# Four local edits in a mixed convolution and attention kernel: order of maxima and products, rounded filter blocks, two fillers, and a sum over rows moved to TensorE

## The diff under test

The four products of the second half of layer 1 (`own_product`, 128x1024 each) are placed between the maxima and the steps of the softmax instead of ahead of them, and the sum for `dc_bias` comes after them. One fp32r mask matmul of 512 columns replaces four of 128 in each bank of layer 1 scores. Filter blocks 2 to 24 are computed as three fp32r matmuls (high x high, high x low, low x high) instead of one fp32 matmul; POOL splits the kernels ahead of it, DVE the tokens, and `u4` holds its columns in the order (position, image). Layer 0 gets two filler matmuls. The out rows of layer 3 are summed by 16 matmuls of 32 columns against `fold_rows` instead of 16 transposes and four reductions on DVE, and the last of 32 divisions is on DVE instead of POOL. Two fillers ahead of the layer 1 transposes are replaced by one of half the width.

```diff
 SCORE0_BANKS, MAX0_FIRST = (0, 1, 2, 3, 5, 6, 7, 4), (0, 2, 4, 5, 7)
 STU_STEPS = [range(a, b) for a, b in ((0, 1), (1, 2), (2, 8), (8, 11), (11, 16))]
+ROUNDED = range(2, 25)
 SPECTRA_BANKS = (4, 5, 6, 7, 0, 3, 1, 2)
...
 DVE_GATES, POOL_GATES = (0, 1, 4), (2, 3, 5, 6, 7)
...
         o3 = sb("o3", P, 8, N)
...
         zp = sb("zp", P, 2 * B, C)
-        sb("kept", P, 10240 - (4872 + 2 * N + 12 * N + 2 * B * C))
+        kept = sb22("kept", P, 10240 - (4872 + 2 * N + 12 * N + 2 * B * C))
         zs = sb22("zs", P, B * N)
         with ExitStack() as early:
...
         g3 = sb22("g3", P, HEADS3 * P)
...
         uv3 = sb("uv3", P, 4, C)
-        sb("kept_too", P, 2 * HEADS3 * P // 2 - 5 * P)
+        kept_too = sb22("kept_too", P, 2 * HEADS3 * P // 2 - 5 * P)
         x0, x1, x2, x3, x4, x5 = (sb(f"x{n}", P, PIX) for n in range(6))
...
         y1 = sb("y1", P, PIX)
...
         mask1 = sb22("mask1", P, 2, P)
...
         table = sb("table", P, 9)
+        fold_rows = sb("fold_rows", P, C)
         gram, lin_m = sb("gram", P, 2 * C), sb("lin_m", P, 2 * C)
...
         choose = sb("choose", P, P)
...
         hker = tile(0, N * C).rearrange("p (l e) -> p l e", e=C)
-        u4, c4 = sb("u4", P, B, N // 4), sb("c4", P, B, N // 4)
+        u4 = sb("u4", P, N // 4, B)
+        c4 = mixers[:, 0:B * (N // 4)].rearrange("p (b n) -> p b n", b=B)
         pick = sb("pick", P, 64)
         arsel = sb("arsel", P, AR * C)
+        hker_high = [zs[:, 512 * n:512 * n + 512] for n in range(4)] + [g3[:, 512:1024], g3[:, 1024:1024 + 3 * P]]
+        hker_low = [kept[:, 0:512], kept[:, 512:1024], kept_too[:, 0:512], kept_too[:, 512:1024], g3[:, 1536:2048], kept_too[:, 1024:1024 + 3 * P]]
+        u_high, u_low = (sb22(name, P, B * N // 4)[:, :] for name in ("u_high", "u_low"))
         span = sb("span", P, HH)
...
             nc.gpsimd.memset(negm[:, :, :, :], 0.0).then_inc(sem("zeroed"), 1)
+            for n, (high, low) in enumerate(zip(hker_high, hker_low)):
+                width = high.shape[1]
+                exact = hker[:, 8 + 16 * n:8 + 16 * n + width // C, :].rearrange("p l e -> p (l e)")
+                link(nc.gpsimd.tensor_copy(high, exact))
+                tt(low, exact, high, ALU.subtract).then_inc(sem("hker_split"), 1)
...
             nc.gpsimd.memset(zp[:, :, 0:1], 1.0).then_inc(sem("zp_ones"), 1)
-            for q in range(QUADS3):
+            for q in range(QUADS3 - 1):
                 pool.wait_ge(sem("raw3"), q + 1)
...
                 if q >= 8 and q % 4 == 0:
...
             act.wait_ge(sem("stu_ps"), 1)
-            nc.scalar.copy(c4[:, :, :].rearrange("p b n -> p (b n)"), ps[:, 2, :]).then_inc(sem("stu_ready"), 1)
+            nc.scalar.copy(c4[:, :, :], ps[:, 2, :].rearrange("p (n b) -> p b n", b=B)).then_inc(sem("stu_ready"), 1)
...
             load_table(ACT.Exp)
...
             for b in range(2, 4):
...
             rows_of_two(3)
+            pe.wait_ge(sem("fg_low"), 5)
+            idle_early(4, 1, N)
             scores0(4, 5)
...
             values0(0)
+            idle_early(4, 1)
...
             scores0(5, 6)
...
                     pe.wait_ge(sem("uT_high"), 2)
+                mm(ps[:, 4 + g, :].rearrange("p (h n) -> p h n", h=4), mask1[:, 0, :], mask1[:, 1:2, :].to_broadcast([P, 4, P]),
+                   start=True, stop=False)
                 for h in range(4 * g, 4 * g + 4):
                     at = ps[:, 4 + g, (h % 4) * P:(h % 4 + 1) * P]
-                    mm(at, mask1[:, 0, :], mask1[:, 1, :], start=True, stop=False)
-                    ins = mm(at, qsb[:, h, :], ksb[:, h, :], start=False, stop=True)
+                    ins = mm(at, qsb[:, h, :], ksb[:, h, :], start=False, stop=(h % 4 == 3))
                 ins.then_inc(sem("s1_ps"), 1)
             pe.wait_ge(sem("mphi_in"), 16)
...
                         ins = mm(ps[:, 4 + i % 4, (e % 2) * N:(e % 2 + 1) * N], mdiag[:, e, :], phis[:, :], start=True, stop=True)
...
-            keep_clock(3, 4)
+            keep_clock(3, 2)
+            keep_clock(3, 1, N)
             pe.wait_ge(sem("prob_ready"), 1)
...
                 ins = tp(ps[:, 4, half * P:(half + 1) * P], pc[:, 8 * half:8 * half + 8, :].rearrange("p h t -> p (h t)"), ident)
...
             nb = N // 4
...
-                ins = mm(ps[:, 2, :].rearrange("p (b n) -> p b n", b=B)[:, :, m:nb],
-                         hker[:, 4 * m:4 * m + 4, :].rearrange("p l e -> p (l e)"), u4[:, :, 0:nb - m],
+                if m in ROUNDED:
+                    n, at = (m - ROUNDED[0]) // 4, (m - ROUNDED[0]) % 4 * P
+                    if at == 0:
+                        pe.wait_ge(sem("hker_split"), n + 1)
+                    if m == ROUNDED[0]:
+                        pe.wait_ge(sem("u_split"), 2)
+                    high, low = (t[n][:, at:at + P] for t in (hker_high, hker_low))
+                    for k, source in ((high, u_high), (high, u_low), (low, u_high)):
+                        mm(ps[:, 2, B * m:B * nb], k, source[:, 0:B * (nb - m)], start=False, stop=False)
+                    continue
+                ins = mm(ps[:, 2, B * m:B * nb],
+                         hker[:, 4 * m:4 * m + 4, :].rearrange("p l e -> p (l e)"), u4[:, 0:nb - m, :].rearrange("p n b -> p (n b)"),
                          start=(m == 0), stop=(m == nb - 1))
...
             pe.wait_ge(sem("stu_ready"), 1)
...
             pe.wait_ge(sem("y3_ready"), B)
-            for g in range(4):
-                for h in range(4 * g, 4 * g + 4):
-                    ins = tp(ps[:, g, (h % 4) * P:(h % 4 + 1) * P], y3T[:, h * P:(h + 1) * P], ident)
-                ins.then_inc(sem("y3_back_ps"), 1)
+            pe.wait_ge(sem("fold_rows"), 1)
+            for h in range(HH):
+                ins = mm(ps[:, 0, h * C:(h + 1) * C], y3T[:, h * P:(h + 1) * P], fold_rows[:, :], start=True, stop=True)
+            ins.then_inc(sem("y3_back_ps"), 1)
             keep_clock(4, 5)
...
             keep_clock(4, 3)
...
             dve.wait_ge(sem("weighed"), 4)
...
                 other_product(n, turned[n - 4]).then_inc(sem("turned_products"), 1)
-            for n in range(4, B):
+            def own_straight(n):
+
                 dve.wait_ge(sem("turned_products"), n - 3)
...
-            dve.wait_ge(sem("u_ready"), 1)
-            link(V.tensor_reduce(dc_bias[:, 0:1], dc_tmp[:, :], AX_X, ALU.add))
-            link(V.tensor_scalar(dc_bias[:, 1:2], dc_bias[:, 0:1], col["proj_skip_b"], col["dc_row"], ALU.add, ALU.mult))
+            own_straight(4)
             for g in range(4):
                 r = slice(4 * g, 4 * g + 4)
+                if g == 1:
+                    own_straight(5)
                 dve.wait_ge(sem("s1_ps"), g + 1)
...
             V.tensor_tensor(pc[:, :, :], pc[:, :, :], over_t(negmax1), ALU.add).then_inc(sem("s1_less_max"), 1)
+            own_straight(6)
             dve.wait_ge(sem("prob_exp"), 1)
...
             V.tensor_tensor(pc[:, :, :], pc[:, :, :], over_t(recip1), ALU.mult).then_inc(sem("prob_ready"), 1)
+            own_straight(7)
             dve.wait_ge(sem("zeroed"), 1)
...
             for odd in range(2):
...
                 ins = V.tensor_copy(pT[:, :, odd, :].rearrange("p a (q u t) -> p a q u t", u=2, t=TT)[:, :, :, odd, :],
...
             ins.then_inc(sem("probT"), 1)
+            dve.wait_ge(sem("u_ready"), 1)
+            link(V.tensor_reduce(dc_bias[:, 0:1], dc_tmp[:, :], AX_X, ALU.add))
+            link(V.tensor_scalar(dc_bias[:, 1:2], dc_bias[:, 0:1], col["proj_skip_b"], col["dc_row"], ALU.add, ALU.mult))
             dve.wait_ge(sem("specT_ps"), 1)
...
             V.tensor_scalar(spec[:, 0, :], ps[:, 2, 0:P], dc_bias[:, 1:2], None, ALU.add).then_inc(sem("specT_dve"), 1)
...
             V.scalar_tensor_tensor(parts, ps[:, 4:8, 0:P], col["key_low"], parts,
...
             chosen(span[:, :], col["spans"], pick[:, 24:28])
+            V.tensor_reduce(fold_rows[:, :], ident.rearrange("p (g c) -> p c g", c=C), AX_X, ALU.add).then_inc(sem("fold_rows"), 1)
             dve.wait_ge(sem("lin_ps"), 2)
...
             dve.wait_ge(sem("lin_ps"), 3)
...
             dve.wait_ge(sem("turned"), 6)
-            V.tensor_copy(u4[:, :, :].rearrange("p b (t k) -> p k (b t)", k=4),
-                               ps[:, 1, :].rearrange("p (k n) -> p k n", k=4)).then_inc(sem("stu_zT_ready"), 1)
+            V.tensor_copy(u4[:, :, :].rearrange("p (t k) b -> p k b t", k=4),
+                               ps[:, 1, :].rearrange("p (k b t) -> p k b t", k=4, b=B)).then_inc(sem("stu_zT_ready"), 1)
+            dve.wait_ge(sem("stu_zT_ready"), 1)
+            V.tensor_copy(u_high, u4[:, :, :].rearrange("p n b -> p (n b)")).then_inc(sem("u_split"), 1)
+            dve.wait_ge(sem("u_split"), 1)
+            V.tensor_tensor(u_low, u4[:, :, :].rearrange("p n b -> p (n b)"), u_high, ALU.subtract).then_inc(sem("u_split"), 1)
             dve.wait_ge(sem("turned"), 7)
...
                                  ALU.mult))
...
                     invert_sums(inverted)
...
```

(13 more changed lines are left out.)

## What the kernel has to compute

```python
# layer 0: attention over 256 pixels for each of 8 images; softmax(f g^T) applied to h
x = x + L0_conv(_gn(x), ...)
# layer 1: attention between the channels (as tokens) of an image, 16 heads, with spectral convolutions
x = x + L1_conv(_gn(x), ...)
t = x.reshape(8, 256, 32)
t = t + L2_attn(_ln_t(t), ...)                # linear attention
# spectral filters: a causal convolution over 256 positions. With the kernels K_l (32 x 32) of one
# chosen weight set it is out[t] = sum_{l <= t} K_l u[t - l], and the first three K_l also take M_u
t = t + L2_ffn(_ln_t(t), sigma, phi, M_u, ...)
# 16-head softmax attention, out @ Wu + bu
t = t + L3_attn(_ln_t(t), Wk, Wq, Wv, Wu, bu)
t = t + L3_ffn(_ln_t(t), router_w, ...)       # 8 experts, the best two of each token
```

## The kernel as it stood

| | |
|---|---|
| median of 3 runs | 374.38 us (374.15 to 376.06) |
| the profiled execution, its span | 373.7 us, 371.9 us |
| busy: PE, DVE, ACT, POOL | 91%, 69%, 48%, 25% of the span |
| chain that ended last | PE 63%, DVE 25%, POOL 4%, ACT 2% |
| causal convolution (L1175), in the chain | starts at 154.18 us, 29.93 us long |
| DVE in 154 to 184 us | busy 0.13 us |
| layer 1 weighings (L1060), in the chain | 93.45 to 98.81 us, PE |
| filter kernels (L1044), first in the chain | starts at 98.81 us, 1.06 us long |
| layer 0: PE granted clock, 21 to 24 us; 24 to 27; 30 to 33 | 1.00; 0.62; 0.74 |
| layer 0: PE busy, 21 to 24 us; 24 to 27 | 1.31 us; 1.74 us |
| `y3T` written by ACT (L816) | 342.17 to 342.54 us |

### One profiled run, no edit

How to read it: one execution, slowest core, us unless ns; L and a number is a source line. 1 busy time by engine, 2 the same in 40 slices (tenths; PEclk the granted TensorE clock), 3 DMA queues, 4 the chain that set the end, 5 groups by cost and what they waited for, 6 DMA issues and landing times.

```text
span 371.9 us, 7403 instructions
## 1 busy us (share of the span) xinstructions
PE 337.8 (91%) x2993; PEld 195.9 (53%) x2993; DVE 255.1 (69%) x511; ACT 177.2 (48%) x368; POOL 92.1 (25%) x166
## 2 busy tenths in 40 slices
PE   4969789999999999899999999999999999998880
PEld 2454255456465666357955555555555555554370
DVE  4785759998154486400065789999989899864967
ACT  2576269522464531000023467766776776664240
POOL 3876069705120100000000001121112112125206
PEclk9988999999999999999989999999999999999996
DMA  7900010001220000000000000000000000000000
GB/s 246 415 2 3 0 31 2 0 0 46 83 96 1 2 4 3 0 0 2 0 2 2 0 3 2 2 3 2 2 2 3 2 3 2 2 1 2 0 2 29
DMA packets 5046, 9.27 MB, mean 25 GB/s; under 512 B 2322, under 2 KB 2962, under 8 KB 4626
## 3 DMA queue, kind: packets, MB, share of 16 engines
q1 hardware_dynamic: 5012, 8.79, 6.7%
HBM read 8.51 MB, written 0.54 MB: 24 GB/s over the span
## 4 chain that ended last, share of the span: by engine, by line
PE 63%; DVE 25%; POOL 4%; ACT 2%; issue 2%; DMA 1%; SPq 0%; DVEq 0%; POOLq 0%; ACTq 0%
PE ps L1202 17%; PE ps L1223 9%; PE ps L1175 8%; PE ps L881 4%; PE ps L1214 3%; PE ps L1208 2%; DVE arena L1508 2%; PE ps L1044 2%; PE ps L1089 2%; PE ps L1196 2%; POOL arena L629 2%; PE ps L1060 1%; DVE wT L1451 1%; DVE negm L1690 1%; PE ps L1234 1%
## 5 line engine op out<-in xcount | busy, mean ns | idle before, releaser
L1690 DVE TENSOR_REDUCE negm<-ps 128x2 f32<-128x512 f32 x128 | 85.4, 675 | 15.7 <-PE ps L1202 14.5
L806 ACT ACTIVATE probT<-ps 128x512 f32<-128x512 f32 x128 | 69.5, 594 | 40.7 <-PE ps L1208 40.7
L1208 PE MATMUL ps<-zmax,wq 32*128 32x256 f32 x512 | 75.8, 400 | 0.0
L1202 PE MATMUL ps<-wq,zr 32*128 32x256 f32 x512 | 73.3, 400 | 0.0
L1202 PEld LDWEIGHTS ps<-wq,zr 32*128 32x128 f32 x512 | 46.3, 184 | 27.2 <-DVE negm L1690 14.3
L613 POOL TENSOR_TENSOR o<-raw,recipT 128x256 f32<-128x256 f32 x32 | 23.5, 734 | 119.0 <-DVE recipT L1712 98.4
L1208 PEld LDWEIGHTS ps<-zmax,wq 32*128 32x128 f32 x512 | 47.9, 184 | 2.2 <-issue 1.2
L881 PE MATMUL ps<-inv,pack_c 128*128 128x512 f32 (+2 forms) x100 | 45.3, 573 | 0.9 <-DVE stat L1420 0.9
L1223 PE MATMUL ps<-probT,zp 128*32 128x256 f32 x512 | 40.5, 389 | 0.8 <-ACT raw L812 0.8
L1175 PE MATMUL ps<-u,arena 128*128 128x512 f32 (+42 forms) x128 | 29.9, 395 | 0.3 <-DVE u L1668 0.3
L881 PEld LDWEIGHTS ps<-inv,pack_c 128*128 128x128 f32 x100 | 17.8, 197 | 16.9 <-issue 14.8
(11 more groups left out here) (335 smaller groups left out, 576.1 us busy)
## 6 DMA issues: line engine op xcount, KB each, us to landing
pack_p<-in_p SPq DMA_DIRECT2D x1, 1372.5 KB, 10.7
fwd<-in_fwd SPq DMA_DIRECT2D x1, 1024.0 KB, 8.6
inv<-in_inv SPq DMA_DIRECT2D x1, 1024.0 KB, 13.1
x<-mix_shifted SPq DMA_DIRECT2D x4, 256.0 KB
fwd<-mix_shifted SPq DMA_DIRECT2D x4, 256.0 KB
kq_fwd<-in_kq_fwd SPq DMA_DIRECT2D x1, 768.0 KB, 6.5
mphi<-in_mphi SPq DMA_DIRECT2D x1, 512.0 KB, 11.2
pack_c<-in_c SPq DMA_DIRECT2D x1, 351.5 KB, 4.7
```

The source lines that it names most:

```text
L806: nc.scalar.activation(probT3[:, h % 8, :], ps[:, 3 + h % 3, :], ACT.Exp, scale=float(C) ** -0.5).then_inc(sem("exp3"), 1)
L1202: return mm(ps[:, score_bank(h), t * N:(t + 1) * N], zr[r, q // 4 * N + t * P:q // 4 * N + (t + 1) * P], wq[r, q % 8, :], start=True, stop ...
L1208: return mm(ps[:, 3 + h % 3, c * N:(c + 1) * N], wq[r, q % 8, c * P:(c + 1) * P], zmax3[r, q % 2, :], start=True, stop=True, tile_position ...
L1690: V.tensor_reduce(negm[:, h // 4 % 2, :, 32 * (h % 4)], ps[:, score_bank(h), :].rearrange("p (t n) -> p t n", t=2), AX_X, ALU.max, negate= ...
```

## Expected

PE was taken to bound the causal convolution, with DVE nearly idle. Convolution -2.1, layer 0 -1.3, layer 1 +0.4 and out rows -0.3 summed to -3.3 us, so 371.1 us, range 368.3 to 373.3 us.

## Measured

The kernel now needs 1.3% more time.

The changed kernel took 379.32 us (median; 378.94 to 381.20), the kernel before 375.03 us (374.15 to 376.06) beside it. The ratio is 1.0126, 95% interval 1.0099 to 1.0153: slower by 1.3%, some 4.7 us. The profiled execution took 379.44 us, with a span of 377.7 us against 371.9 us. The two profiles differ by 5.8 us, the medians by 4.3 us, so shifts read from the profiles are too large by 1 to 1.5 us in sum. Two disturbed executions, of 382.71 and 1785.10 us, both of the kernel before with the new order of maxima and products, are left out of all medians and ratios.

A forecast was written before the change was run, and what follows sets the result against it.

The forecast's parts named there:

- POOL's splitting of the filter kernels: Ahead of the convolution: some 12 us of POOL work from 130 us on should hide; no time in the sum.
- way to the other side: Strongest opposite case: fillers lengthen the slow stretch 1 us, memset delay costs 1.5 us, DVE loses 2 us to POOL: 376.5 us.
- The convolution: Blocks 2 to 24 in the PE-bound convolution: three fp32r matmuls replace one fp32, 15.6 us become about 13.7 us; -2.1 us taken.
- The splitting of the tokens on DVE: At the convolution: DVE's splitting of the tokens should hide behind blocks 0 and 1.
- Layer 0: Two fillers fit into PE's waits; if they hold the clock, about 2 us of 25 to 33 us go; -1.3 us taken.
- Layer 1: Products fill waits, weighings could start 1.3 us sooner, but POOL's memset waits for the last product: no gain, +0.4 us.
- The out rows: Layer 3 end: division on DVE -0.6 us, new matmuls on PE +0.3 us; together -0.3 us.
- The last division on DVE: At the out rows: the division on DVE replaces 1.01 us of POOL, -0.6 us.
- the sums on PE: At the out rows: 32 fp32 records at some 0.11 us each, 3.5 us against 3.3 us before, +0.3 us.

## Looking back

### Why the prediction was wrong

**The main cause.** The prediction forecast 371.1 us, a gain of 3.3 us, and the kernel lost 4.7 us. The step that failed is the half sentence that POOL's splitting of the filter kernels, some 12 us beside the layer 2 normalization, would hide: it stood in the sum with 0 us, without a reason. What it left out is what POOL's work does to DVE, which at that moment carries the chain (the work that ended last, followed back). While POOL ran, single DVE instructions waited until POOL's instruction was done: a square of 128x512 took 1.64 us instead of 0.69 us, a step on 16 elements 1.09 us instead of 0.17 us. That delayed the first gram matmul by 4.5 us; PE, short of work until then, ran the gram matmuls and the next ones at 1.2 GHz, which cost another 2.4 us: 6.9 us in all ahead of the convolution. Added alone to the kernel before, with nobody reading its results, the splitting took 6.1 us (ratio 1.0176). With the splitting taken away from POOL, ACT making the high tiles alone, and as many matmuls on PE, the changed kernel took 373.9 us, 5.2 us less. These two runs show the cause. How it divides into DVE's stretched instructions and PE's clock is read from the traces; no run separates them.

The Trainium skill (SBUF — State Buffer, "Who interferes with whom") states that DVE and GpSimd (POOL in the profile) share one pair of ports under an exclusive lock, and that a DVE instruction with two SBUF inputs contends with a GpSimd instruction that reads SBUF. By the same section `tensor_scalar` can take the shared pair too, `tensor_reduce` never contends on Trainium2, and the one that issues first has the pair for its whole instruction while the other fully blocks. The trace agrees: a DVE product of 16 elements a partition with two SBUF inputs ended at 138.93 us and a `tensor_scalar` at 137.03 us, 0.02 and 0.03 us behind POOL's subtractions, while the reduction kept its 0.69 us. The last step of the normalization, which started 0.02 us ahead of POOL's subtraction, kept its 0.69 us too, and there POOL took 1.80 us. The prediction had named the effect only in its way to the other side, at 2 us; it was 4.5 us, plus the clock.

**The convolution, forecast at -2.1 us: right in mechanism, too small.** The 69 rounded matmuls of blocks 2 to 24 took 12.9 us, where the forecast had about 13.7 us, and the stage went from 29.93 to 27.06 us, -2.9 us. With the splitting taken away from POOL it was -2.9 us as well. The splitting of the tokens on DVE did hide behind the first two blocks.

**Layer 0, forecast at -1.3 us: right in sign, and its size not settled.** The two fillers alone brought 0.9 us (ratio 0.9976, interval 0.9960 to 0.9992). They did not hold the clock in every execution: in single profiles of kernels that all have them, the stretch at a granted clock of 0.50 lasted from nothing to about 10 us. The profile of the changed kernel was 1.5 us late after layer 0. That shift is not the fillers' doing: alone they helped, and a profile of the kernel before with POOL's splitting alone, which has no fillers, was 2.4 us late there with an equally long stretch. Which executions get which stretch stays open.

**Layer 1, forecast at +0.4 us: the chain was read rightly, the cost was larger.** The products between the maxima moved the end of the last product, POOL's memset waits for that, ACT's copies for the memset. PE stood idle for 2.1 us before the first filter kernel (100.61 us), which started 0.3 us later, net of the layer 0 shift. But the order alone cost 1.6 us in time (ratio 1.0042, interval 1.0026 to 1.0058). A possible reason stands in one trace, of the changed kernel with the rounding undone: there PE's clock fell to 0.50 behind that wait, and the way from the first filter kernel to the next stage's matmuls was 3.92 us instead of 2.25 us. But that execution was the longest of nine, and in the three other traces that have this order the clock behind the wait stayed at 1.00. So the cause of the other 1.3 us stays open.

**The out rows, forecast at -0.3 us: +0.1 us by the trace.** The last division on DVE brought 0.5 us (forecast 0.6), the sums on PE cost 0.6 us (forecast 0.3): 32 records at 0.118 us each instead of 0.11 us. What was not forecast is that in two of the four profiles that have these sums the clock fell to half during or behind them, and the fillers that were to bridge DVE's normalization then took 8.6 and 9.4 us instead of about 7 us, and ended 0.6 and 1.4 us after it.

**The sum by the runs.** Rounding (1.0126 / 1.0049 = 1.0077), order of the maxima 1.0042 and fillers 0.9976 multiply to 1.0095, against 1.0126 measured. The rest, 0.3%, lies within the intervals or in the edits that were not run alone: the out rows, the one wide mask matmul, and the changed fillers ahead of the layer 1 transposes. The prediction gave the last two no term, and what they cost or bring isn't shown.

### What to carry to other kernels

Before work is put on an idle POOL, look at which DVE instructions run at that time: here those with two SBUF inputs, and tensor-scalar ones from SBUF to SBUF, waited for the end of a POOL instruction that read SBUF and had started first, however short they were themselves (1.09 us instead of 0.17 us). Starting the work 6 us later only picked other victims, because DVE carries the chain there too: the kernel took 380.49 us. ACT's six copies to the high tiles cost nothing here; the six subtractions were not tried there. A wait that is made longer can also cost twice on PE: once as the wait, and once as matmuls at half clock behind it (4.5 us and 2.4 us here). And fillers that just bridge a wait at the full clock can become the end of the chain when the clock falls.

### What the runs showed of the hardware that was not expected

- POOL's instructions suffered as well: a subtraction of 128x512 took 1.26 us with DVE idle and 1.59 or 1.80 us where a DVE instruction had started first.
- The length of the low-clock stretch in layer 0 varied between the profiles, from none to about 10 us. A kernel's time varied with its mean granted clock: with ACT splitting the ten executions lay between 372.16 us (0.977) and 377.41 us (0.959), while the kernel before stayed within 374.18 and 375.98 us (0.979 to 0.974). In which layer the clock was low in the executions without a profile isn't known.
- fp32r matmuls with 128x128 weights and 496 columns followed each other at 0.22 us, those with 512 columns, in layer 1 of the kernel before, at 0.24 us. 32 fp32 records with 128x128 weights and only 32 columns came at 0.118 us each, against 0.43 us for 512 columns: a sixteenth of the columns took more than a quarter of the time.
